# Keys over four banks, sums two units behind, and an earlier split of x, until queries begin

**Profile.** The page is one execution under the profiler, slowest core; times in us unless marked ns, Lnnn a source line. Parts: engine busy times, 40 slices in busy tenths (PEclk is TensorE's granted clock), DMA queues, the critical chain, the costliest instruction groups (busy, mean ns, idle before and its releaser), DMA issues.

```text
span 1417.2 us, 29650 instructions
## 1 busy us (share of the span) xinstructions
PE 1375.7 (97%) x10965; PEld 1069.5 (75%) x10965; DVE 973.7 (69%) x2230; ACT 886.4 (63%) x2296; POOL 517.1 (36%) x457
## 2 busy tenths in 40 slices
PE   4989999999999999999999999999999999999988
PEld 3777777777777777777777777777777777777754
DVE  7757767677676766767677676766767667664566
ACT  2457676666657566665666667576665666666564
POOL 2553433334343343433334343343433334343100
PEclk9999999999999999999999999999999999999999
DMA  7778998989899899999989889899989989877688
GB/s 235 157 163 187 212 201 194 216 193 218 200 196 216 184 225 200 207 206 194 219 191 219 201 192 214 189 224 197 204 210 194 218 188 222 191 165 150 134 171 201
DMA packets 637728, 279.82 MB, mean 197 GB/s; under 512 B 571024, under 2 KB 572048, under 8 KB 637584
## 3 DMA queue, kind: packets, MB, share of 16 engines
q1 hardware_dynamic: 636496, 277.92, 88.8%
q10 hardware_dynamic: 1088, 0.00, 0.0%
HBM read 68.16 MB, written 67.11 MB: 95 GB/s over the span
## 4 chain that ended last, share of the span: by engine, by line
PE 86%; ACT 1%; DVE 1%; DMA 0%; issue 0%; ACTq 0%; DVEq 0%
PE ps L773 7%; PE ps L774 7%; PE ps L775 7%; PE ps L790 7%; PE ps L792 7%; PE ps L791 7%; PE ps L755 7%; PE ps L757 7%; PE ps L756 7%; PE ps L736 7%; PE ps L737 7%; PE ps L738 7%; PE ps L805 0%; PE ps L807 0%; PE ps L806 0%; ACT ps L412 0%
## 5 line engine op out<-in xcount | busy, mean ns | idle before, releaser
L336 POOL TENSOR_TENSOR xsp<-xn,xsp 128x1024 f16<-128x1024 f32 (+1 forms) x129 | 272.3, 2111 | 670.5 <-ACT xsp L394 623.2
L421 ACT ACTIVATE late<-ps,rden 128x256 f16<-128x256 f32 x512 | 214.5, 470 | 282.8 <-DVE rden L622 281.8
L614 DVE SCALAR_TENSOR_TENSOR klo<-ps,khi 128x512 f16<-128x512 f32 x256 | 177.0, 692 | 221.0 <-ACT khi L400 220.7
L755 PE MATMUL ps<-xt,khi 128*128 128x258 f16 x1024 | 279.6, 273 | 9.3 <-DVE klo L614 5.6
L736 PE MATMUL ps<-wkh,xsp 128*128 128x256 f16 x1024 | 279.7, 273 | 4.2 <-POOL xsp L336 4.1
L773 PE MATMUL ps<-by,xsp 128*128 128x256 f16 x1024 | 278.8, 272 | 3.5 <-DVE late L628 3.5
L757 PE MATMUL ps<-xt,klo 128*128 128x258 f16 x1024 | 280.6, 274 | 0.0
L738 PE MATMUL ps<-wkh,xsp 128*128 128x256 f16 x1024 | 279.7, 273 | 0.0
L737 PE MATMUL ps<-wkl,xsp 128*128 128x256 f16 x1024 | 279.7, 273 | 0.0
L775 PE MATMUL ps<-by,xsp 128*128 128x256 f16 x1024 | 279.1, 273 | 0.0
L774 PE MATMUL ps<-by,xsp 128*128 128x256 f16 x1024 | 279.0, 272 | 0.0
(11 more groups left out here) (110 smaller groups left out, 1843.2 us busy)
## 6 DMA issues: line engine op xcount, KB each, us to landing
xs<-in_x SPq DMA_DIRECT2D x128, 512.0 KB, 4.5
out<-xs SPq DMA_DIRECT2D x127, 512.0 KB, 3.2
xt<-xsp SPq DMA_TRANSPOSE x128, 4.9
late<-late SPq DMA_TRANSPOSE x120, 4.5
late<-in_L_conv_w_qkv SPq DMA_DIRECT2D x3, 256.0 KB, 9.7
out<-xs SPq DMA_DIRECT2D x2, 256.0 KB, 3.1
late<-in_L_conv_w_proj SPq DMA_DIRECT2D x1, 256.0 KB, 10.8
by<-bx SPq DMA_TRANSPOSE x16, 4.8
```

The costliest lines, as they stand in the source:

```text
L755: T.matmul(ps_sum(h), kh, ones, start=(first and n == 0), stop=False)
```

**Starting point.**

| what | value |
|---|---|
| median of three runs | 1419.12 us (1418.82 to 1419.62) |
| the profiled execution's own time, and its span | 1418.94 us, 1417.2 us |
| TensorE busy over the span | 1375.7 us (97%) |
| VectorE, ScalarE, GpSimd busy | 69%, 63%, 36% |
| DMA engines' mean busy share, 0 to 20 us and 20 to 40 us | 0.91, 0.54 |
| TensorE busy in 0 to 20, 20 to 40 us | 2.80, 15.71 us |
| TensorE busy in 40 to 70, 70 to 90 us | 27.83, 16.70 us |
| first matmul of queries starts at | 91.4 us |

**Computes.**

```python
xf = gn(x).reshape(B, C, N)                         # 16, 256, 4096
qkv = einsum('oc,bcn->bon', w_qkv, xf)
q, k, v = relu(q), relu(k), concat(v, ones)
kv = einsum('bnc,bnv->bcv', k, v)                   # sums over all points of an image
out = einsum('bnc,bcv->bnv', q, kv)
out = out[..., :-1] / (out[..., -1:] + 1e-5)
y = einsum('oc,bcn->bon', w_proj, out)
y = (y - bn_mean) * bn_gamma / sqrt(bn_var + 1e-5) + bn_beta
return x + y
```

**Change tried.** Until queries begin, keys rotate over four PSUM banks (2 to 5) and four buffers of `khi` and `klo`; keys wait for `klo` of four units before. Sums come two units after their keys, and go back to one around halves 18 to 22: no sums in half 18, two in half 19, two in half 22. ScalarE writes the hi part of a chunk two chunks ahead (it was one). VectorE makes the lo part of the first chunk and of half of the second, which GpSimd did. 14 chunks are loaded at the start (it was 12). On VectorE and ScalarE the set-up of the projection comes behind the first unit, and statistics of the second image come earlier. The scaling of the first image's query weights on GpSimd comes behind chunk 10 (it was 9), and sums of the first image are taken out in half 17 (it was 16).

```diff
+    KR = 4
-    FIRST = 3 * NCH // 2
+    FIRST = 2 * NCH - 2
...
+    WIDE = 2 * QLAG
+    sums_at = {}
+    for unit in range(2 * NC):
+        if unit < 2 * NCH:
+            half = unit + 2
+        elif unit < 2 * NCH + 4:
+            half = max(unit + 2, 2 * NCH + 3)
+        else:
+            half = max(unit + 1, 2 * NCH + 6)
+        sums_at.setdefault(half, []).append(unit)
+    split_at = {2 * (g - 2): g for g in range(2, SR)}
+    split_at.update({2 * NCH - 3: NCH, 2 * NCH - 2: NCH + 1})
+    del split_at[2 * NCH - 4]
+    split_at.update({2 * (g - 1): g for g in range(SR, NC)})
...
-            return ps[:, 2 + unit % 2, :].rearrange("p (n c) -> p n c", n=2)
+            return ps[:, 2 + unit % (KR if unit < WIDE else 2), :].rearrange("p (n c) -> p n c", n=2)
...
+        def weights_behind(b):
+            return NCH * (b + 1) + (2 if b == 0 else 1)
...
+                if half == 2 * NCH + 2:
+                    turn_between(0)
...
-            for i in range(2):
-                half = slice(i * CH // 2, (i + 1) * CH // 2)
-                normalise(0, half)
-                split_lo(0, i, half)
-            for g in range(1, NC):
+            normalise(1, half_of(1))
+            split_lo(1, 1, half_of(1))
+            for g in range(2, NC):
                 normalise(g)
                 split_lo(g)
...
-                if u >= 2:
-                    act.wait_ge(s_sum, u - 1)
-                A.activation(khi[:, u % 2], ps_k(u), ACT.Relu).then_inc(s_khi, 1)
+                if u >= KR:
+                    act.wait_ge(s_sum, u - KR + 1)
+                A.activation(khi[:, u % KR], ps_k(u), ACT.Relu).then_inc(s_khi, 1)
...
+            def split_first(n):
+                g, i = divmod(n, 2)
+                at = half_of(i)
+                for h in range(H):
+                    V.tensor_scalar(xn[:, h, at], xs[:, g, h, at], gneg[:, 0, h:h + 1], grstd[:, 0, h:h + 1],
+                                    ALU.add, ALU.mult).then_inc(s_xn, 1)
+                dve.wait_ge(s_xn, H * (n + 1))
+                dve.wait_ge(s_xhi, n + 1)
+                V.tensor_tensor(xsp[:, g, 1, :, at], xn[:, :, at], xsp[:, g, 0, :, at], ALU.subtract
+                                ).then_inc(s_xlo, 1)
+                dve.wait_ge(s_xlo, n + 1)
...
-            projection()
-            for g in range(NCH, NCH + 3):
-                channel_stats(g)
+            for n in range(3):
+                split_first(n)
+            stats_at = {1: (0,), 3: (1,), 5: (2, 3), 6: (4,), 8: (5,), 9: (6, 7)}
...
-                if u >= 2:
+                if u >= WIDE:
                     pe.wait_ge(s_klo, u - 1)
+                elif u >= KR:
+                    pe.wait_ge(s_klo, u - KR + 1)
...
-                    if 0 <= u - 1 < 2 * NC:
-                        sums(u - 1)
-                    if s == 0 and i == 0:
+                    for unit in sums_at.get(u, ()):
+                        sums(unit)
+                    if s == 1 and i == 0:
                         pe.wait_ge(s_pvn, 2)
                         turn(7, halves(pv)).then_inc(s_wt, 1)
```

More of the change, by code:

```diff
@@ L54, in attention_program @@
     assert sum(len(chunks) for chunks in bias_at.values()) == NC
+    WIDE = 2 * QLAG
[12 more added lines that the diff above has]
+    split_at.update({2 * (g - 1): g for g in range(SR, NC)})
+    assert sorted(split_at.values()) == list(range(2, NC))
+    CASTS = 2 * (EARLY - 1)
     LAST_SUMS = 2 * (NC + QLAG - NCH)
@@ L83, in attention_program @@
         xt = sb("xt", [P, 2, 2, H, CB, TP], F16)
-        khi = sb("khi", [P, 2, 2, C], F16)
-        klo = sb("klo", [P, 2, 2, C], F16)
+        khi = sb("khi", [P, KR, 2, C], F16)
+        klo = sb("klo", [P, KR, 2, C], F16)
         late = sb("late", [P, 16 * C])
@@ L228, in split_count, with half_of @@
         def split_count(g, i=1):
-            return 1 + i if g == 0 else g + 2
+            return 2 * g + 1 + i if g < 2 else g + 3
+        def half_of(i):
+            return slice(i * CH // 2, (i + 1) * CH // 2)
+        def weights_behind(b):
+            return NCH * (b + 1) + (2 if b == 0 else 1)
         block = ctx.enter_context(nc.Block())
@@ L303, in _ @@
                     turn_q(s - QLAG - 1)
+                if half == 2 * NCH + 2:
+                    turn_between(0)
                 if i == 0 and s + 1 < NC:
                     turn_x(s + 1)
-                if i == 0 and s and s % NCH == 0 and s <= NC:
+                if i == 0 and s > NCH and s % NCH == 0 and s <= NC:
                     turn_between(s // NCH - 1)
@@ L324, in normalise @@
                 pool.wait_ge(s_norm, b + 1)
-                if g:
-                    pool.wait_ge(s_xlo, split_count(g - 1))
-                if b and g % NCH == 2:
+                pool.wait_ge(s_xlo, split_count(g - 1) if g > 1 else split_count(1, 0))
+                if b and g - 1 == weights_behind(b - 1):
                     pool.wait_ge(s_wqlo, H * b)
@@ L339, in queries_weights @@
             def queries_weights(b):
-                g = NCH * (b + 1) + 1
+                g = weights_behind(b)
                 product = xn[:, 0, :].rearrange("p (h c) -> p h c", h=H)
@@ L351, in queries_weights @@
                                             bx[:, 1, 0, :, h, :], ALU.subtract).then_inc(s_wqlo, 1)
-            for i in range(2):
-                half = slice(i * CH // 2, (i + 1) * CH // 2)
-                normalise(0, half)
-                split_lo(0, i, half)
-            for g in range(1, NC):
+            normalise(1, half_of(1))
+            split_lo(1, 1, half_of(1))
+            for g in range(2, NC):
                 normalise(g)
                 split_lo(g)
-                if g % NCH == 1 and g > 1:
+                if g >= NCH and g == weights_behind(g // NCH - 1):
                     queries_weights(g // NCH - 1)
@@ L446, in _ @@
             group_std(0)
-            for i in range(2):
-                split_hi(0, i, slice(i * CH // 2, (i + 1) * CH // 2))
+            for g in range(2):
+                for i in range(2):
+                    split_hi(g, i, half_of(i))
             for s in range(NC + OLAG):
@@ L456, in _ @@
                         k_hi(u)
-                    if i == 0 and s + 1 < NC:
-                        if s + 1 < EARLY:
-                            split_hi(s + 1)
-                        else:
-                            cast_hi(s + 1)
-                    if s and s % NCH == 0 and s <= NC and i == 0:
+                    if u in split_at:
+                        if u < CASTS:
+                            split_hi(split_at[u])
+                        else:
+                            cast_hi(split_at[u])
+                    if u == 2 * NCH + 1 or (s > NCH and s % NCH == 0 and s <= NC and i == 0):
                         sums_out(s // NCH - 1)
                         queries_weights(s // NCH - 1)
-                    if s == 0 and i == 0:
+                    if s == 1 and i == 0:
                         act.wait_ge(s_wt, 3)
@@ L472, in _ @@
                             add_bias(g)
-                    if i == 1 and s % NCH == NCH - 2 and s + 2 < NC:
+                    if i == 1 and s == NCH - 3:
+                        group_std(1)
+                    if i == 1 and s > NCH and s % NCH == NCH - 2 and s + 2 < NC:
                         group_std(s // NCH + 1)
@@ L613, in k_lo @@
                 dve.wait_ge(s_khi, u + 1)
-                V.scalar_tensor_tensor(klo[:, u % 2], ps_k(u), 0.0, khi[:, u % 2],
+                V.scalar_tensor_tensor(klo[:, u % KR], ps_k(u), 0.0, khi[:, u % KR],
                                        ALU.max, ALU.subtract).then_inc(s_klo, 1)
@@ L690, in _ @@
                         q_lo(uq)
-                    if s == 0 and i == 0:
+                    if u == 0:
+                        projection()
+                    if u == 2:
+                        queries_scale()
+                    if u == 4:
                         projection_lo()
-                    if s == 1 and i == 0:
-                        queries_scale()
-                    if s == 3 and i == 0:
+                    if u == 7:
+                        attention_scales()
+                    if u == 14:
                         vectors()
[L697 to L701, removed]
+                    for j in stats_at.get(u, ()):
+                        channel_stats(NCH + j)
+                    if u == 2 * NCH + 1 or (s > NCH and s % NCH == 0 and s <= NC and i == 0):
                         sums_out(s // NCH - 1)
@@ L706, in _ @@
                         channel_stats(s + LEAD - 1)
-                    if i == 1 and s % NCH == NCH - 3 and s + 3 < NC:
+                    if u == 2 * (NCH - 3):
+                        stages = list(group_stats(1))
+                    if i == 1 and s > NCH and s % NCH == NCH - 3 and s + 3 < NC:
                         stages = list(group_stats(s // NCH + 1))
@@ L726, in keys @@
                 g, i = divmod(u, 2)
```

(10 more changed lines are left out.)

**Estimate beforehand.** The prediction took TensorE, busy 97% of the span, to bound the kernel. 9.9 us won by the first queries, less 1.8 (0.8 wait for weights, 1 other late pieces), made about 8 us: 1411.0 us, between 1407.5 and 1414.8.

**After the run.** Faster: a run takes 0.57% less time than it did.

The kernel took 1411.27 us (median of four runs, 1409.70 to 1411.81) after 1419.17 us before: a ratio of 0.9943, 95% interval 0.9931 to 0.9955. That is 7.9 us, and it was all won ahead of 150 us: the sums that wait for klo at 147.65 us in the trace before do so at 139.76 us in the trace after. From 0 to 20 us and from 150 to 1300 us TensorE's busy time is the same in both traces to a hundredth (2.80 us and 1149.04 us). Between 20 and 150 us TensorE sat idle 130 - 117.45 = 12.55 us before, and 130 - 124.97 = 5.03 us after.

What follows compares the result with a forecast made beforehand.

Steps and rivals of the forecast that it cites:

- TensorE bounds the kernel, so what the head wins reaches the end: Whole kernel: TensorE is busy 97% of the span, its order behind the head unchanged, so head gains should reach the end.
- Late klo and split would stop nothing up to the queries: First sums to queries: neither late klo nor splits stop TensorE; 19 sums and 18 keys take 48.4 us, turns 0.8.
- The reason given for the lag: Head, before the queries: klo may come two units later, so a late klo (4.2 us of waits) should not stop TensorE.
- The start, 2 us won: First keys about 0.7 us before 25.06; first sums about 31.0 instead of 31.65, a third unit of keys already done.
- The weights of the first queries, 0.8 us of wait given back: First queries: weights' transpose about 7.8 us after keys of unit 16, landing near 12.6; queries could begin at 11.8 us.
- The window of the klo waits: Between the last set-up matmul and the first queries: 4.2 us of TensorE's some 10 us of waits are for klo.
- 9.9 were forecast: At the first queries: reached at 80.2 instead of 91.4 us with one more unit of sums behind them, 9.9 us won.
- the 1 us allowed for other late pieces: Given back from the head's gain: 1 us for late pieces other than the first image's query weights.

**Why the prediction was right, and where it missed.**

The main cause of the measured 7.9 us: from its first sums to the first queries TensorE no longer waits. Those waits were 7.7 us in the kernel before (for klo, for the split of x, for the transposes of x and for taking out the sums) and none from 30 us to the queries' turn at about 80 us after. Two parts of the change share that, and neither replaces the other. With the split of chunks 2 to 7 put back to one chunk ahead, the kernel took 1415.1 us and waited 2.9 us for GpSimd; with banks and lag both put back it took 1415.5 us and waited 2.9 us for klo and 1.2 us for the first transpose.

- **TensorE bounds the kernel, so what the head wins reaches the end.** This held: from 150 to 1300 us TensorE is busy 1149.04 us in both, and the 7.9 us by which the kernel after is ahead at 140 us are still there at its end.
- **Late klo and split would stop nothing up to the queries.** It held: 37 units of keys and sums ran without a gap from the first sums at 30.74 us to about 80.1 us, 49.3 us where 49.2 were forecast. The reason given for the lag was only half right. It was to outwait a late klo; with the lag alone put back (1414.8 us) klo cost 1.2 us, and 1.9 us were the wait for the first transpose, which the third unit of keys otherwise fills. It is the two more banks that outwait VectorE's long pieces: with them alone put back (1413.7 us) the keys waited 3.0 us for klo.
- **The start, 2 us won.** The size held: the first sums came 0.9 us earlier and behind one more unit of keys, 1.31 us. The first keys, which VectorE's split was to release 0.7 us earlier, came 0.49 us earlier. What that is worth at the end is not shown: with GpSimd splitting the first chunk and a half again the kernel took 1410.2 us, no more than with the change, but in its profiled execution the queries came 0.8 us later, and the clock did not fall behind them.
- **The weights of the first queries, 0.8 us of wait given back.** This term failed. The forecast put the transpose of these weights 7.8 us behind the keys of unit 16 and gave it 4.8 us to land. GpSimd ended its last split ahead of the weights only at 73.27 us, so that the transpose was issued about half a microsecond later than that, and it landed after 5.8 us. The queries waited 2.2 us. A load ahead of the transpose in the queue was not the reason: moved away, 5.7 us and 2.2 us remained.
- **TensorE's clock was not in the sum.** After that wait it fell to half and cost 1.7 us in the profiled execution. The Trainium skill ("TensorE: Matmul & The Clock Gate", "What's actually happening") says that the clock is gated to half or full by how busy the engine has been of late, and that the same kernel can differ there from run to run; this case agrees, with 1409.70 us at a clock of 1.000 and 1411.05 to 1411.81 us at 0.998.
- **The window of the klo waits.** Of the 4.2 us that the forecast placed ahead of the first queries, 1.2 us lie behind them (they begin at 91.4 us in the kernel before):

```profile
103.72 0.27 PE L755 MATMUL ps<-xt,khi 128*128 128x258 f16 x1 [0.34 <-DVE klo L614]
...
108.89 0.28 PE L755 MATMUL ps<-xt,khi 128*128 128x258 f16 x1 [0.82 <-DVE klo L614]
```

The change removed these stops too, and nothing in the sum stood for them. With two shorter ones, at 106.6 and 135.4 us, they cost 2.0 us, counted from start to start of the matmuls against their usual distance.

The forecast of 1411.0 us thus came out near 1411.27 partly by errors that cancel, which is luck. When the queries' turn came the kernel was 10.0 us ahead (91.4 to 80.1 us, less the 1.31 us of one unit of sums that it had still to do), where 9.9 were forecast. Their wait took 2.4 us of that, counted from the turn, and the clock 1.7: about 3 us more than the 0.8 set down. Against that stand the 1 us allowed for other late pieces, which did not come, and the 2.0 us of stops behind the first queries that went away unforeseen. Together these give 10.0 - 2.4 - 1.7 + 2.0 = 7.9 us.

What stays open: why the first transposed weights need 5.1 to 6.3 us in the changed kernel and its six variants, where the kernel before had 4.4, and what the kernel would take if the queries did not wait; nothing beyond moving the one load was tried. Nor was every part of the change undone by itself: the two more loads at the start, the new order of set-up and statistics on VectorE and ScalarE, and the later taking out of the first image's sums were in every run, so their shares are not known.

**What to carry to other kernels.**

Look at what an engine in program order waits for in the head, and give each late producer its own slack: more buffers where the consumer reuses a bank, a longer lag where it reads a result, an earlier start where it reads an input. Taking back the banks, the lag or the earlier split cost 2.4, 3.6 and 3.9 us of 7.9 here by the medians, so none was the whole. They do not simply add up either: with banks and lag both put back, klo and the first transpose cost 4.1 us of waits, against 3.4 and 3.1 us with one of them put back. When a head gets faster, follow the next dependence that used to have slack (here the turned weights, which landed about 2.2 us ahead of the queries before: issued at 84.84 us, landed 4.4 us later, wanted at 91.4): its wait is paid, and here it was paid nearly twice, 2.2 us of waiting and 1.7 us more when the clock fell after it.

**What the runs showed of the hardware.**

A wait of 2.2 us in a stretch that was otherwise full was followed by 3.4 us at a granted clock of 0.50 in the profiled execution. In two of the experiments the clock fell as well, after waits of 2.4 us (with the split put back to one chunk ahead) and 2.2 us (with the load moved). Two others showed no fall after waits of 2.1 us (banks and lag put back) and 2.0 us (GpSimd splitting the first chunks). With the lag alone put back the fall came earlier, from 31 to 34 us (0.50), after the wait of 1.9 us for the first transpose, and none came after its later wait of 2.3 us. So the length of the wait alone does not decide it here.

The first keys show the half pace without the granted clock showing it: from 24.57 to 28.8 us their matmuls came 0.21 us apart, and from 29.00 us 0.11 us, while the granted clock reads 1.00 throughout. In the kernel before it was the first unit only, 11 of these longer steps in place of 20. The 9 more cost some 0.9 us, more than the 0.49 us by which the keys began earlier.

A small piece on VectorE took four times what it took in the kernel before. VectorE's rows and GpSimd's row of the kernel after:

```profile
67.39 2.00 DVE L577 TENSOR_SCALAR oscale<-bs 128x2 f32<-128x2 f32 x1
69.42 0.16 DVE L578 TENSOR_TENSOR oscale<-oscale,pmax 128x2 f32<-128x2 f32 x1
```

```profile
67.24 2.12 POOL L365 TENSOR_TENSOR xsp<-xn,xsp 128x1024 f16<-128x1024 f32 x1
```

Two elements a partition took 2.00 us, ending as GpSimd's subtraction ended at 69.36 us; the same line took 0.49 us in the kernel before. The Trainium skill ("Advanced Engine Details and Errata", "Mode Summary") says that VectorE's second port into SBUF is shared with GpSimd, and that GpSimd's instructions and VectorE's two-port ones block each other. These rows agree with it, though no run here isolated it. It is a source of late klo: with two banks and two buffers put back the same piece took 2.00 us again, from 70.10 us, klo came behind it at 72.32 and the keys waited 1.6 us. In that kernel a 128x128 copy took 2.06 us, ending within 0.1 us of another of GpSimd's subtractions, where the copy took 0.23 us in the kernel before. With four banks klo came at 69.62 us, behind the piece shown, and nothing waited.
